# A decoder layer on one core: expert-weight scaling on GpSimd in 16 single products, x of two batches in one load, and the work order planned anew

## The diff under test

It has three parts.

1. The stage `fold` is split: 16 stages of one product each, where there were 8 of two. The planner counts 0.9 for each, and lets fold i follow the scores of attention unit 22 + i (`F_UNITS`). That need is the planner's alone: in the code a fold waits, as before, only for `l_wm`.
2. x of batches 0 and 1 comes in one load of 224 KB, the first on the queue, in place of two loads of 112 KB. `stats` of batch 1 no longer waits for the causal masks.
3. The table `BIAS` is new in most of its entries, and so the order on every engine changes from about the middle of the attention on.

```diff
+F_UNITS = [UNITS[22 + i] for i in range(2 * NE)]
...
-        "W": (2.46, 2.43), "bq": (1.0, 1.0), "fold": (1.79, 1.79), "foldq": (1.16, 1.13),
+        "W": (2.46, 2.43), "bq": (1.0, 1.0), "fold": (0.9, 0.9), "foldq": (1.16, 1.13),
...
-    "P": {"gx": 166, "qTf": 147},
+    "P": {"gx": -341, "qTf": -280, "stats2": -156},
...
-        for i in range(NE):
-            add("P", ("fold", i), 1.8, 150 + i, [("S", ("later", NE // 2 + NE // 2 * (i // 4)))])
+        for i in range(2 * NE):
+            add("P", ("fold", i), 0.9, 150 + i, [("S", ("later", NE // 2 + NE // 2 * (i // NE))), ("T", ("S", F_UNITS[i]))])
...
-            e.dma_start(xbo[:, 0:1, :], x[:, 0:1, :]).then_inc(l_x0, 16)
+            e.dma_start(xbo[:, 0:2, :], x[:, 0:2, :]).then_inc(l_x0, 16)
...
-            e.dma_start(xbo[:, 1:2, :], x[:, 1:2, :]).then_inc(l_cm, 16)
...
-                        e.wait_ge((l_x0, l_cm, l_x, l_x, l_late)[min(b, 4)], (16, 32, 16, 16, 48)[min(b, 4)])
+                        e.wait_ge((l_x0, l_x, l_late)[min(b // 2, 2)], (16, 16, 48)[min(b // 2, 2)])
...
-                    e.wait_ge(l_cm, 32)
+                    e.wait_ge(l_cm, 16)
...
-                    e.wait_ge(l_wm[b // 4], (80, 64)[b // 4])
-                    for i in range(2):
-                        w = wm[:, b * WC + 768 * i:b * WC + 768 * i + 768]
-                        e.tensor_scalar(w, w, nwc[:, i:i + 1], 1.0, ALU.mult, ALU.mult).then_inc(p_fw, 1)
+                    e.wait_ge(l_wm[b // NE], (80, 64)[b // NE])
+                    w = wm[:, b // 2 * WC + 768 * (b % 2):b // 2 * WC + 768 * (b % 2) + 768]
+                    e.tensor_scalar(w, w, nwc[:, b % 2:b % 2 + 1], 1.0, ALU.mult, ALU.mult).then_inc(p_fw, 1)
```

More of the change, by code:

```diff
@@ L89 @@
 BIAS = {
[L90 to L98, removed]
-    "P": {"gx": 166, "qTf": 147},
+    "T": {"G": -41, "R": -538, "Sc": -269, "Ss": -734, "at": -34, "cb": 354, "fT": 284, "fo": 1425, "inf": 68,
+          "kTx": -262, "logits": 242, "nrm1": -117, "okx0": 47, "okx1": 13, "onT0": -246, "onT1": -352,
+          "oproj0": -210, "ovx0": 60, "pkf": 410, "pvs": 1027, "pvx": 197, "qTx": 355, "qgT": -15, "regs": -118,
[5 rows of a table added]
+    "A": {"dec": 64, "dre": 117, "es": 53, "fT": 137, "kTx": -134, "oTc": -233, "oTs": -84, "qTx": -87,
+          "qe": -110, "qgT": -431, "qx": 251, "rwe": 83, "siT": -331, "sig": 6, "xnT1": -95},
+    "P": {"gx": -341, "qTf": -280, "stats2": -156},
     "S": {},
@@ L318, in tile @@
         add("A", ("x", t), 0.37, r - 40, [("T", ("x", t))])
-        add("T", ("pkf", t), 1.72, r, [("A", ("x", t)), ("V", ("ls", t - 2)), ("T", ("regs", g)), ("P", ("fold", NE - 1))],
+        add("T", ("pkf", t), 1.72, r, [("A", ("x", t)), ("V", ("ls", t - 2)), ("T", ("regs", g)), ("P", ("fold", 2 * NE - 1))],
             ("V", ("kk", t)))
```

## The computation

```
x1 = x  + selfattn(layernorm(x))            # causal, 16 heads of 16
x2 = x1 + crossattn(layernorm(x1), ctx)     # 375 context rows, integer mask
h  = rms_norm(x2, norm_w)                   # then a mixture of 8 experts, top 2 of softmax(h @ Wg.T)
q, k, v, f = h @ Wq.T, h @ Wk[e].T, h @ Wv[e].T, h @ Wf[e].T
o  = gated slot attention (4 heads, 64 slots, chunks of 64), each expert and batch by itself
out = rms_norm(sum over the 2 experts of o * routing weight, gnorm_w) @ Wo.T
```

## Baseline

| what | value |
|---|---|
| median of 3 runs | 458.89 us (458.06 to 460.75) |
| the profiled execution's own time | 465.27 us |
| its span, first to last instruction | 463.5 us |
| granted TensorE clock, mean | 0.985 |

### Profiler output for the unedited kernel

One profiled execution on the slowest core, in us unless ns is written; L12 is line 12 of the kernel. 1 busy time (PEld: TensorE's weight loads), 2 busy tenths in 40 slices (PEclk: granted clock), 3 DMA queues, 4 the chain that ended last, 5 costly groups with the idle time before them and its releaser, 6 DMA issues.

```text
span 463.5 us, 12880 instructions
## 1 busy us (share of the span) xinstructions
PE 433.2 (93%) x4632; PEld 315.2 (68%) x4632; DVE 314.2 (68%) x1034; ACT 245.7 (53%) x663; POOL 179.8 (39%) x240
## 2 busy tenths in 40 slices
PE   6898999999999488999988999999999999999997
PEld 5776576766677266666655665565677876888885
DVE  2846868765695974678586459976565875785663
ACT  5032342244443143444634877787877777666552
POOL 5523331313732613155132378455653413534220
PEclk8999999999999799999998999999999999999999
DMA  7867323533626225110111144454742313222201
GB/s 203 157 208 225 116 83 115 152 141 96 208 46 189 80 74 165 62 37 31 44 35 36 58 154 124 160 175 143 243 143 72 106 64 129 70 62 71 62 11 59
DMA packets 24046, 51.07 MB, mean 110 GB/s; under 512 B 3121, under 2 KB 13786, under 8 KB 23986
## 3 DMA queue, kind: packets, MB, share of 16 engines
q1 hardware_dynamic: 20146, 38.02, 26.4%
q0 software_dynamic: 3440, 11.15, 8.9%
q10 hardware_dynamic: 400, 1.10, 0.8%
HBM read 28.75 MB, written 21.50 MB: 108 GB/s over the span
## 4 chain that ended last, share of the span: by engine, by line
PE 78%; DVE 7%; ACT 6%; issue 4%; POOL 2%; another core or an unknown queue 1%; DMA 1%; ACTq 1%; SPq 1%; DVEq 0%; POOLq 0%
PE ps L783 69%; PE ps L786 8%; ACT pT L1533 2%; DVE mk L1311 2%; DVE jnk L1263 1%; POOL xs_d L1745 1%; DMA cst<-in_consts 1%; ACTq L1501 0%; POOL xs L1762 0%; ACT sq L1566 0%; POOL Wb L1777 0%; ACT yq L1560 0%; ACT xnT L1516 0%; DVE tk L1303 0%
## 5 line engine op out<-in xcount | busy, mean ns | idle before, releaser
L1533 ACT ACTIVATE pT<-ps 125x672 f32<-125x672 f32 (+1 forms) x96 | 60.5, 666 | 81.3 <-PE ps L783 74.5
L783 PE MATMUL ps<-wm,xsT 128*128 x232 | 85.1, 497 | 0.7 <-ACT qgT L1644 0.4
L1263 DVE CUSTOM_DVE_ANT_0 jnk<-ps,mkb 112x375 bf16<-112x375 f32 x128 | 63.1, 544 | 21.5 <-PE ps L783 21.3
L783 PEld LDWEIGHTS ps<-wm,xsT 128*128 128x128 f32 x232 | 40.6, 190 | 25.7 <-issue 23.0
L1762 POOL DMA_INDIRECT xs<-xs_d,idg x29 | 29.0, 1001 | 24.6 <-PE ps L786 12.0
L783 PE MATMUL ps<-cxT,cqT 32*112 32x375 f32 x256 | 28.4, 515 | 5.8 <-ACT pT L1533 3.1
L783 PE MATMUL ps<-q,cxT 32*125 32x112 f32 x768 | 29.5, 282 | 0.0
L783 PEld LDWEIGHTS ps<-q,cxT 32*125 32x125 f32 x768 | 23.8, 183 | 7.6 <-issue 7.6
L1807 POOL TENSOR_TENSOR qg<-okb,dc 112x256 f32<-112x256 f32 x16 | 11.9, 745 | 39.6 <-ACT okb L1631 39.4
L783 PE MATMUL ps<-mkT,idb 125*125 125x336 bf16 x128 | 24.4, 313 | 3.0 <-ACT oT L1544 1.7
L1631 ACT ACTIVATE okb<-okb,sm 112x64 f32<-112x64 f32 x64 | 21.4, 336 | 10.7 <-DVE sm L1440 10.7
(11 more groups left out here) (242 smaller groups left out, 1055.2 us busy)
## 6 DMA issues: line engine op xcount, KB each, us to landing
kd_d<-kd SPq DMA_DIRECT2D x29, 384.0 KB
xs_d<-xs SPq DMA_DIRECT2D x8, 896.0 KB, 4.2
wm<-in_wmoe SPq DMA_DIRECT2D x8, 768.0 KB, 5.0
cxT<-in_ctxT SPq DMA_DIRECT2D x32, 93.8 KB, 3.4
cx<-in_ctx SPq DMA_DIRECT2D x8, 375.0 KB
mki<-in_mask SPq DMA_DIRECT2D x8, 164.1 KB
mti<-in_maskT SPq DMA_DIRECT2D x8, 164.1 KB
out<-xbo SPq DMA_DIRECT2D x8, 112.0 KB, 1.8
```

The source lines that it names most:

```text
L783: return e.matmul(o, l, r, start=start, stop=stop)
L1263: e.tensor_tensor_reduce(jnk[:, j % 2, :], ps[0:S, bk, 0:NK], mkb[:, b % 2, :], 1.0, -3e38, ALU.add, ALU.max, mxz[:, n % 2, 0, c:c + 1]).t ...
L1533: e.activation(pT[0:w, n % RP, 2 * i:2 * i + 2, 0:m], ps[0:w, b0:b1 + 1:b1 - b0, 0:m], ACT.Exp).then_inc(a_pT, 1)
```

## Timing with the edit

The edit saved 1.5% of the run time.

The changed kernel takes 453.99 us (median of 4 runs, 452.49 to 454.43), the kernel before 459.31 (median of 4, 458.06 to 460.75). The recorded ratio of the two is 0.9854 with a 95% interval of [0.9824, 0.9883]; the two medians alone would give 0.988. So the gain is 5.3 us by the medians and 6.7 by the ratio, where 10.5 was forecast (458.9 to 448.4): faster, but by half to two thirds of the forecast. Two timed executions of the unchanged kernel before, one in experiment 1 and one among those that experiments 8, 11 and 12 are compared with, took 801 us, and no ratio counts them.

What follows compares the result with a forecast made beforehand. TensorE, busy 433.2 of 463.5 us, was taken to bound the kernel. 6.27 + 1.5 - 0.8 + 2.05 + 1.6 = 10.6 us off the profiled 465.27, scaled by 0.986, gave 448.4 us, range 444.5 to 456.

Steps and rivals of the forecast that it cites:

- the likeliest case: Whole kernel: all terms come as summed, 448.4 us, own range 445.2 to 451.6, chance 0.50.
- third rival: Routing and tiles: the new order brings one or two new 3.2 us waits, taking back 3 to 6 us; chance 0.20.
- The stall: At 152 us: TensorE's 6.4 us wait goes because `mk` no longer meets a row of folds; gain 6.27 us.
- first rival: At 152 us: the stall is not in the timed runs or not cured; 456.0 us, chance 0.12.
- The clock behind the stall: From 159 us: TensorE no longer works at half clock after the stall; gain 1.5 us, bounds 0 and 1.76.
- Folds catching `xn`: Between a norm's last GpSimd step and the addition: a fold makes VectorE's `xn` late; cost 0.8 us, bounds 0 and 3.5.
- x in one load and the clock of the start: At the start: transposes begin at 6.0 instead of 8.03 us, gain 2.05; first passes at full clock, gain 1.6.
- sign that no idle piece of over 3 us would be left: In the changed profile: TensorE's idle time has no piece of over 3 us behind the start, if right.
- The new order: Every engine from shortly before the first fold: the rearranged rest gains 0, with a spread of 3.2 us either way.
- The merged load lands late: At the start: `stats` at 5.84 us, the start loses 0.15 and keeps the slow clock; 452.2 us, chance 0.10.
- late gathers: Tile stage: gathers 0.5 us late in each of 29 tiles cost TensorE 14.5 us; 462.7 us, chance 0.08.

Runs made afterwards that it cites:

- experiment 1: The kernel before, unchanged, traced a second time: 461.79 us, ratio 1.001.
- experiment 8: The kernel before with each fold of two products made into two stages of one product, in the same places: 459.93 us, ratio 0.9993.
- experiment 11: The changed kernel with `nwc` loaded early and the router's weights folded behind the first norm's addition: 449.28 us, ratio 0.9777.
- experiment 12: The kernel before with one x load, second row of folds moved later, `nwc` loaded early, router's fold behind the first norm's addition: 446.76 us, 0.9717.
- experiment 2: The kernel before with only its second row of eight folds moved behind the pad of batch 5 on GpSimd: 451.63 us, ratio 0.9808.
- experiment 9: The kernel before with three small VectorE copies issued ahead of the `mk` of batch 1 instead of behind it: 461.62 us, ratio 1.0017.
- experiment 7: The changed kernel with the second eight folds put back in one row, ahead of the `mkb` of batch 5: 461.67 us, ratio 1.0005.
- experiment 3: The kernel before with only x of batches 0 and 1 put in one load: 458.43 us, ratio 0.9949.
- experiment 4: The changed kernel with the 1 KB load of `nwc` issued early, ahead of `wxs`: 449.53 us, ratio 0.9759.
- experiment 5: The changed kernel with the router's weights folded later in GpSimd's row, behind the first norm's addition, loads unchanged: 449.04 us, ratio 0.9776.
- experiment 10: The kernel before with one x load, the second row of folds moved behind the pad of batch 5, and `nwc` loaded early: 448.33 us, 0.9769.
- experiment 6: The changed kernel with its first zero fill (896 KB) held back for two more attention units: 450.0 us, ratio 0.9781.

## Review

### Why the prediction was right and wrong

Forecast 448.4, range 444.5 to 456.0, measured 453.99: the range held, the likeliest case did not come. The time lies in the third rival's span (a new wait takes back 3 to 6 us), but that rival put the wait into the order from the first fold on.

- *The stall* (6.27): right, and in all five traces that have the row in its old place; the first rival is refuted by experiments 1 and 2. Its diagnosis was half right. The row of folds holds `mk`, but not for its two inputs (experiment 9), and "not let in between two" is not a law (experiment 7). The Trainium skill's rule in "SBUF — State Buffer", section "SBUF: two separate sides", that the ports are held for one whole instruction, fits experiment 7 (0.39 us to the next boundary) and does not fit experiments 8 and 9 (6.46 us, and 6.63 for the two copies, to the end of the row). Section "Who interferes with whom" of the same page counts copies among what can contend; experiment 9 agrees, with the 6.63 us.
- *The clock behind the stall* (1.5): mis-sized as a fixed price. By the estimate of experiment 1 it was 1.5 in one execution, 1.9 to 2.1 in three others and 5.3 in another, and stall and clock together gave 8.8 us in the runs, where 6.27 + 1.5 - 0.8 was forecast, 7.0.
- *Folds catching `xn`* (0.8): did not come; no `xn` of the changed trace runs long beside a fold.
- *x in one load and the clock of the start* (2.05 + 1.6 = 3.65): 3.90 came, as forecast (transposes at 5.72, passes in 2.01; the passes were as quick in eight of the nine traces with one load). **The step that failed is that this gain was booked as net.** GpSimd's wait for the router's loads and its slack of 4.30 us behind it stood in the trace of before; an earlier norm eats the slack one for one, and the part asked what the loads would delay only up to the first projection. In the changed trace the fold could start 7.35 us later, and TensorE waited 5.70 us, so the prediction's sign that no idle piece of over 3 us would be left did not come. Alone, this part gave 2.3 us (experiment 3).
- *The new order* (0 within 3.2): together with the new places of the folds it costs some 2.8 us (experiments 11 and 12), inside its spread.
- *The merged load lands late* and *late gathers*: refuted, by `stats` at 3.40 us and by 0.3 us of idle time.

On 459.3 the folds (-8.8) and the start (-3.9, from its trace) give -12.7 us, and the old order with four edits, which keeps both, measured -13.0. The new order takes back 2.8 and the wait for GpSimd 3.5 (experiment 11; 4.4 by experiment 4), which leaves -6.4, where the change measured -6.7 by its ratio and -5.3 by the medians. These last two terms are differences between measured kernels, so only the first agreement is a test, and each measured term is known to a microsecond or two. The traced spans differ by 10.9, close to the 10.6 of the sum, by chance: 3.8 us of that are the two waits of the first trace that did not come again.

### What to carry to other kernels

When a stage moves earlier, look for the queues that it passes through later and read the slack there: an engine that waits for A, and then waits 4.30 us for your stage, can lend it 4.30 us and no more, and less if A is a load that comes later for it. Where a row of one engine stands on a load, order the row so that what others wait for goes ahead (experiment 5). Where loads share a semaphore, find out from their packets which of them is late before moving one: with `nwc` moved to the front, the fold still stood until 35.59 in experiment 10. Long rows of one engine belong where nobody needs that engine or the ports it holds; where they stand matters, how finely they are cut does not by itself.

### What was not expected of the hardware

- A VectorE copy of 128x8 with one input in SBUF was held 6.6 us by a row of eight GpSimd products (experiment 9), while in experiment 7 the same copies passed another such row in 0.92. There the first copy began with the row, at 151.60; whether that decides stays open.
- Of one load of 264 KB (`wqm`), 40 of the 128 rows began 3.9 to 9.1 us behind the other 88 in every one of fourteen traces, the last row at 30.6 to 38.6 us; what holds them was not settled (experiment 6).
- After a stall of 6.4 us TensorE did 3.5 us of work at 0.50 in the first trace and 12.0 in the second, in the same kernel (experiment 1).
- The granted clock column reads 1.00 also where a trace has no clock record. In experiment 4's trace the records begin at 10.5 us; the first 16 passes took 3.73 us, about what they take at the lower level (3.64 in the earlier trace rows), and the column reads 1.00 there; later ones took 2.04:

```profile
6.89 3.73 PE L784 MATMUL ps<-xnT,wqk 128*128 128x112 f32 x16 [0.49 <-ACT xnT L1517]
```

```profile
7.00:10.00 3.00, 3.00 (x15) 3.00 (x15) 0.53 (x3) 1.32 (x1) 0.21 (x2) 1.00 0.93 261
```
